# Sixteen residual matrix products: the first matrix taken in pieces, and x_lo last at the start of each later one

## The chip, the cores and the metric

The kernel runs on one core of one Trainium2 chip. The metric is device time in microseconds (us) of one execution. Before the change three runs took 190.83, 191.03 and 191.06 us, with a median of 191.03 us.

## The reference

For each of B = 16 matrices the token picks one of 100 matrices T, and the output is x plus their product:

```
Tb  = T[itok - 1]                           # (16, 512, 512), a token of 0 or below wraps round
out = x + einsum('bij,bjk->bik', Tb, x)     # x: (16, 512, 512), float32
```

## The kernel before

**Numerics.** The residual is folded in: the identity is added to T, so that one product (T + I) x gives the output. TensorE (PE) takes each operand as a rounded part and the rest: `x_hi`, `x_lo`, `Tt_hi`, `Tt_lo` (Tt is T transposed, as PE wants it). Each block product is a sum of three: hi times hi, hi times `x_lo`, and `Tt_lo` times `x_hi`.

**Tiling.** A matrix b has 512 rows, cut in C = 4 row blocks r of 128 and 4 column blocks c of 128. One row block of the output is 12 matmuls of 128x512 in one PSUM bank, so a matrix is 48 matmuls. Matrices alternate between two slots s of every tile. The name (b, r) is used below for row block r of matrix b, and T(b), x(b), y(b) for the three megabytes of matrix b that are moved.

**Work of the engines for a matrix.** SyncE (SP) issues the loads of x (one DMA) and T (four DMAs), and the store of y. GpSimd (POOL) adds the identity to T in SBUF (L166). VectorE (DVE) transposes T in four steps (L390), and subtracts the rounded parts to get `Tt_lo` (L408) and `x_lo` (L401, in halves). ScalarE (ACT) rounds x (L324, in halves) and T (L334), and evicts the finished blocks from PSUM (L339). All of this is in a fixed order on each engine, written out by hand; semaphores tie the engines together. SP's order in the loop is: load x(b+3) once `x_lo` of matrix b+1 is done, load T(b+3), store y(b). ACT begins a matrix by waiting for the store of two matrices before, and only then rounds the next x.

**Matrix 0.** There is nothing to overlap with at the start, so matrix 0 is done otherwise. Its T is loaded in row order (`T0_rows`, four DMAs, one for each r). DVE adds the identity to block r = 0 (L427), POOL to the others (L159). PE transposes each block by matmuls with the identity (L271) into PSUM that the accumulation of matrix 1 does not need yet, ACT rounds it from there (L329), and DVE takes the rest (L408). x(0) is loaded whole by one DMA that ACT issues (L353); ACT rounds its left half, DVE its right half (L423). Before T arrives, PE runs idle matmuls on the identity (`warm_up`, L304): 9 ahead of the first transposes and 3 behind.

**Around matrix 0.** SP issues, in this order: the tokens, the four `T0_rows`, the four parts of T(1), x(1), x(2), T(2) (L207 to L215). DVE's list goes on, behind the rests of blocks (0, 0) and (0, 1): wait for T(1), transposes 0 and 1 of T(1), rest of (0, 2), transposes 2 and 3, rest of (0, 3), rest of (1, 0), both halves of `x_lo` of matrix 1, the three rests left (L433 to L444).

**Row block r = 0 of later matrices** (`stage`, L245 to L257) is taken by halves of x: for the left half 2 products hi, 2 of `Tt_lo`, 2 of `x_lo`, then the same for the right half.

Of the kernel before, what the change touches and what calls it, by code (L numbers as in the profile page):

```python
# [38 lines left out]
def cond_resid_kernel(nc: bass.Bass, x: bass.AP, itok: bass.AP, T: bass.AP, out: bass.AP):  # L39
# [5 lines left out]
    WARM_UP, KEEP_WARM = 9, 3  # L45
# [26 lines left out]
    with ctx:  # L72
# [8 lines left out]
        diagonal_mask = sb("diagonal_mask", [P, P], F32)  # L81
        x_sb = [sb(f"x_sb{s}", [P, C, D], F32) for s in range(SLOTS)]
# [10 lines left out]
        acc_ps = [[ctx.enter_context(nc.psum_tensor(f"acc_ps{s}_{r}", [P, D], F32)) for r in range(C)]  # L93
                  for s in range(SLOTS)]
# [4 lines left out]
        Tt0_ps = [acc_ps[1][r][:].rearrange("p (c m) -> p c m", c=C) for r in range(C)]  # L99
# [40 lines left out]
        def _(pool):  # L140
# [33 lines left out]
        def _(sp):  # L174
# [63 lines left out]
        def _(pe):  # L238
            def product(s, r, c, T_part, x_part, first=False, last=False):
                return nc.tensor.matmul(acc_ps[s][r][:], T_part[s][:, r, c], x_part[s][:, c], start=first, stop=last)  # L240

            def stage(b, s):
                for r in range(C):
                    pe.wait_ge(Tt_hi_ready, b * C + r + 1)
                    if r == 0:  # L245

                        for half in range(HALVES):
                            cs = range(half * HC, (half + 1) * HC)
                            pe.wait_ge(x_hi_ready, b * HALVES + half)
# [6 lines left out]
                            for c in cs:  # L256
# [9 lines left out]

            def transpose_T0(r):

                pe.wait_ge(T0_ready, r + 1)
                for c in range(C):  # L270
                    last = nc.tensor.transpose(Tt0_ps[r][:, c], T0_rows[:, r, c::C], identity[:])  # L271
                last.then_inc(T0_transposed, 1)

            def first_stage():

                pe.wait_ge(Tt_hi_ready, 1)
                for half, ready in enumerate((x_hi_ready, x0_right_hi_ready)):
                    pe.wait_ge(ready, 1)
                    for c in range(half * HC, (half + 1) * HC):
                        product(0, 0, c, Tt_hi, x_hi, first=(c == 0))  # L280
# [4 lines left out]
                for half in range(HALVES):
                    pe.wait_ge(x_lo_ready, half + 1)
                    for c in range(half * HC, (half + 1) * HC):
                        last = product(0, 0, c, Tt_hi, x_lo, last=(c == C - 1))
                last.then_inc(multiplied, 1)
# [184 lines left out]
```

## Time and profile before

| | |
|---|---|
| median of three runs | 191.03 us |
| the profiled execution's own time | 191.01 us |
| its span, first to last instruction | 189.2 us |
| PE busy | 182.9 us (97%) |
| DVE busy | 139.5 us (74%) |
| ACT busy | 100.4 us (53%) |
| bytes moved | 50.40 MB, 266 GB/s over the span |

Times in the rows are microseconds from the span's start; the profiled execution's own time has 1.8 us around the span. In a row of the timeline stand start, duration, engine and line, then the tile written, the tiles read, and how many instructions were merged; in brackets, how long the engine idled before it and who ended the wait. PEld is PE's weight load, SPq and ACTq are the queues that issue DMAs.

### The profile page before, as it was taken

Reading aid. Unit: us, or ns where it says so; the run is one execution under the profiler, and the core shown is the slowest. Engines: PE = TensorE matmul, PEld = TensorE weight load, DVE = VectorE, ACT = ScalarE, POOL = GpSimd, SP = SyncE. Lnnn points to the kernel's source line nnn. Section 1 sums busy time; section 2 is a strip of 40 time slices with the busy share of each in tenths; the row PEclk is TensorE's granted clock in tenths of the full one; section 3 lists DMA queues with packets and bytes.
Section 4 is the critical chain, followed back from the end, with each engine's and each line's share of the span. In section 5 each row is a group of like instructions: output and inputs, shape, how many; then the busy total and the mean of one; then the engine's idle time right before and its main releaser. Section 6 shows DMA issues by size and latency. Waiting matters only on the chain.

```text
span 189.2 us, 2701 instructions
## 1 busy us (share of the span) xinstructions
PE 182.9 (97%) x808; PEld 151.7 (80%) x808; DVE 139.5 (74%) x158; ACT 100.4 (53%) x161; POOL 14.2 (8%) x29
## 2 busy tenths in 40 slices
PE   6799999999999999999999999999999999999992
PEld 6688888888888888888888878888888888888881
DVE  0637989788686968679577796989779696987700
ACT  2325946482845538265282754658284554828421
POOL 4221020201010010100101001010100001010000
PEclk9999999999999999999999999999999999999998
DMA  5899979999999999999999999999999999962173
GB/s 208 286 234 404 201 232 232 402 209 378 225 326 285 231 374 163 361 223 241 349 178 355 236 292 319 237 369 208 395 219 335 285 308 305 265 257 87 52 281 111
DMA packets 37447, 50.40 MB, mean 266 GB/s; under 512 B 1602, under 2 KB 32578, under 8 KB 33474
## 3 DMA queue, kind: packets, MB, share of 16 engines
q1 hardware_dynamic: 37154, 49.16, 97.6%
q10 hardware_dynamic: 288, 1.18, 1.8%
q8 instruction: 2, 0.03, 0.1%
q14 instruction: 3, 0.02, 0.0%
HBM read 33.55 MB, written 16.78 MB: 266 GB/s over the span
## 4 chain that ended last, share of the span: by engine, by line
PE 94%; DMA 2%; SPq 0%; ACT 0%; issue 0%; DVE 0%; DVEq 0%
PE acc_ps L240 92%; DMA T_rows<-in_L_cond_T_dram 2%; PE acc_ps L271 1%; DMA itok_sb<-in_itok_B_dram 1%; PE acc_ps L304 1%; SPq L177 0%; DVE T_rows L427 0%; ACT y_sb L380 0%; ACT y_sb L381 0%; SPq L211 0%; DVEq L425 0%
## 5 line engine op out<-in xcount | busy, mean ns | idle before, releaser
L240 PE MATMUL acc_ps<-x_hi,Tt_hi 128*128 128x512 f32 x256 | 94.9, 392 | 0.0
L240 PE MATMUL acc_ps<-x_lo,Tt_hi 128*128 128x512 f32 x256 | 94.4, 390 | 0.0
L390 DVE STREAM_TRANSPOSE Tt_sb<-T_sb 128x512 f32<-128x512 f32 x60 | 64.8, 1109 | 12.5 <-POOL T_sb L166 12.5
L240 PE MATMUL acc_ps<-x_hi,Tt_lo 128*128 128x512 f32 x256 | 71.2, 390 | 0.0
L240 PEld LDWEIGHTS acc_ps<-x_hi,Tt_hi 128*128 128x128 f32 x256 | 48.4, 190 | 10.3 <-ACT Tt_hi L329 0.4
L240 PEld LDWEIGHTS acc_ps<-x_lo,Tt_hi 128*128 128x128 f32 x256 | 47.9, 188 | 10.3 <-DVE x_lo L401 0.3
L240 PEld LDWEIGHTS acc_ps<-x_hi,Tt_lo 128*128 128x128 f32 x256 | 47.9, 188 | 9.8
L408 DVE TENSOR_TENSOR Tt_lo<-Tt_sb,Tt_hi 128x512 fp32r<-128x512 f32 x60 | 40.4, 677 | 18.9 <-ACT Tt_hi L334 17.1
L334 ACT CAST Tt_hi<-Tt_sb 128x512 fp32r<-128x512 f32 x60 | 37.1, 620 | 32.4 <-DVE Tt_sb L390 32.4
L324 ACT CAST x_hi<-x_sb 128x1024 fp32r<-128x1024 f32 x31 | 32.6, 1052 | 38.9 <-DMA out_dram<-y_sb 35.5
L339 ACT COPY y_sb<-acc_ps 128x512 f32<-128x512 f32 x63 | 36.5, 582 | 5.2 <-PE acc_ps L240 5.1
L401 DVE TENSOR_TENSOR x_lo<-x_sb,x_hi 128x1024 fp32r<-128x1024 f32 x32 | 38.9, 1218 | 0.0
L166 POOL TENSOR_TENSOR T_sb<-T_sb,diagonal_mask 128x128 f32<-128x128 f32 x15 | 9.5, 632 | 148.0 <-DMA T_sb<-in_L_cond_T_dram 148.0
L304 PE MATMUL acc_ps<-identity 128*128 128x128 f32 x24 | 5.7, 427 | 1.5 <-POOL identity L143 1.5
L304 PEld LDWEIGHTS acc_ps<-identity 128*128 128x128 f32 x24 | 5.3, 331 | 1.5 <-POOL identity L143 1.5
L329 ACT CAST Tt_hi<-acc_ps 128x512 fp32r<-128x512 f32 x4 | 2.3, 586 | 6.3 <-PE acc_ps L271 6.3
L423 DVE CAST x_hi<-x_sb 128x1024 fp32r<-128x1024 f32 x1 | 0.7, 694 | 5.6 <-DMA x_sb<-in_x_dram 5.6
L271 PE MATMUL acc_ps<-identity,T_rows 128*128 128x128 f32 x16 | 3.0, 319 | 1.3 <-DVE T_rows L427 1.3
L408 DVE TENSOR_TENSOR Tt_lo<-acc_ps,Tt_hi 128x512 fp32r<-128x512 f32 x4 | 2.7, 666 | 2.0 <-ACT Tt_hi L329 2.0
L271 PEld LDWEIGHTS acc_ps<-identity,T_rows 128*128 128x128 f32 x16 | 2.6, 208 | 1.8 <-DVE T_rows L427 1.6
L159 POOL TENSOR_TENSOR T_rows<-T_rows,identity 128x128 f32<-128x128 f32 x3 | 2.5, 834 | 4.9 <-DMA T_rows<-in_L_cond_T_dram 4.8
L324 ACT ACT_TABLE_LOAD x1 | 1.3, 1283 | 1.1 <-PEq L463 1.1
(11 smaller groups left out, 3.6 us busy)
## 6 DMA issues: line engine op xcount, KB each, us to landing
T_sb<-in_L_cond_T_dram SPq DMA_DIRECT2D x60, 256.0 KB, 8.3
x_sb<-in_x_dram SPq DMA_DIRECT2D x15, 1024.0 KB, 8.9
out_dram<-y_sb SPq DMA_DIRECT2D x15, 1024.0 KB, 10.8
x_sb<-in_x_dram ACTq DMA_DIRECT2D x1, 1024.0 KB, 4.8
T_rows<-in_L_cond_T_dram SPq DMA_DIRECT2D x4, 256.0 KB, 3.9
out_dram<-y_sb SPq DMA_DIRECT2D x3, 256.0 KB, 3.5
out_dram<-y_sb SPq DMA_DIRECT2D x1, 128.0 KB, 2.1
out_dram<-y_sb ACTq DMA_DIRECT2D x1, 128.0 KB, 2.3
```

What stands on the lines that cost most here:

```text
L159: nc.gpsimd.tensor_tensor(own, own, identity[:], ALU.add).then_inc(T0_ready, 1)
L166: nc.gpsimd.tensor_tensor(own_diagonal(s), own_diagonal(s), mask, ALU.add).then_inc(T_ready, 1)
L240: return nc.tensor.matmul(acc_ps[s][r][:], T_part[s][:, r, c], x_part[s][:, c], start=first, stop=last)
L271: last = nc.tensor.transpose(Tt0_ps[r][:, c], T0_rows[:, r, c::C], identity[:])
L304: nc.tensor.matmul(acc_ps[1][C - 1][:, 0:P], identity[:], identity[:], start=True, stop=True)
L324: nc.scalar.copy(x_hi[s][:, cs], x_sb[s][:, cs]).then_inc(x_hi_ready, 1)
L329: nc.scalar.copy(Tt_hi[0][:, r], Tt0_ps[r]).then_inc(Tt_hi_ready, 1)
L334: nc.scalar.copy(Tt_hi[s][:, r], Tt_sb[:, r]).then_inc(Tt_hi_ready, 1)
L339: nc.scalar.copy(y_sb[s][:, r], acc_ps[s][r][:]).then_inc(y_ready, 1)
L390: nc.vector.transpose(Tt_sb[:, r].rearrange("p c (a h) -> p h c a", a=BLK), T_sb[s][:, r::C].rearrange("p h (n c) -> p h c n", n=BLK)).the ...
L401: nc.vector.tensor_tensor(x_lo[s][:, cs], x_sb[s][:, cs], x_hi[s][:, cs].bitcast(F32), ALU.subtract).then_inc(x_lo_ready, 1)
L408: nc.vector.tensor_tensor(Tt_lo[s][:, r], whole, Tt_hi[s][:, r].bitcast(F32), ALU.subtract).then_inc(Tt_lo_ready, 1)
```

## The change

It takes matrix 0 in smaller pieces. x(0) is loaded in halves: the left half by ACT, the right half by SP, behind block r = 0 of T(0) and ahead of blocks 1 to 3. Blocks c = 1, 2, 3 of row block 0 are transposed as soon as they have landed, block c = 0 (which holds the diagonal) after the identity was added; ACT rounds c = 1, then c = 2 and 3, then c = 0. The 12 products of row block 0 are put in the order in which their operands come. The right half of x(0) is rounded half by ACT, half by DVE. The idle matmuls read a zeroed tile of their own, 11 ahead of the transposes and none behind. PSUM is one tile of four banks for each slot, and the transposed blocks of T(0) lie elsewhere in it: r = 0 spread over the four banks of slot 1, r = 1 in the last bank of slot 0. PE waits once more ahead of (0, 3) for the rest of (0, 1). In `stage`, r = 0 of every later matrix now takes 4 products hi, 4 of `Tt_lo`, then the `x_lo` of the left half and of the right half. POOL no longer waits for DVE's addition to block 0.

The diff, cut to its core:

```
-    WARM_UP, KEEP_WARM = 9, 3
+    WARM_UP = 11
+        def Tt0_ps(r):
+            if r == 0:
+                return acc_ps[1][:, :, 0:P]
+            bank = acc_ps[0][:, C - 1] if r == 1 else acc_ps[1][:, r - 1]
+            return bank.rearrange("p (c m) -> p c m", c=C)
...
-            pool.wait_ge(T0_ready, 1)
             for r in range(1, C):
                 pool.wait_ge(T0_loaded[r], MOVED)
...
             for r in range(C):
                 sp.dma_start(T0_rows[:, r], T_rows[t, :, r].rearrange("o m j -> (o m) j")
                              ).then_inc(T0_loaded[r], 16)
+                if r == 0:
+                    sp.dma_start(x_sb[0][:, halves(1)], x_rows[0, :, halves(1)]).then_inc(x0_right_loaded, 16)
...
             def stage(b, s):
                         for half in range(HALVES):
-                            cs = range(half * HC, (half + 1) * HC)
                             pe.wait_ge(x_hi_ready, b * HALVES + half)
-                            for c in cs:
+                            for c in range(half * HC, (half + 1) * HC):
                                 product(s, r, c, Tt_hi, x_hi, first=(c == 0))
-                            pe.wait_ge(Tt_lo_ready, b * C + r + 1)
-                            for c in cs:
-                                product(s, r, c, Tt_lo, x_hi)
+                        pe.wait_ge(Tt_lo_ready, b * C + r + 1)
+                        for c in range(C):
+                            product(s, r, c, Tt_lo, x_hi)
+                        for half in range(HALVES):
                             pe.wait_ge(x_lo_ready, b * HALVES + half + 1)
...
             def first_stage():
+                pe.wait_ge(T0_loaded[0], MOVED)
+                for c in (1, 2, 3):
+                    transpose_first_block(c)
+                pe.wait_ge(T0_ready, 1)
+                transpose_first_block(0)
+                pe.wait_ge(x_hi_ready, 1)
+                pe.wait_ge(Tt0_hi_parts_ready, 1)
+                product(0, 0, 1, Tt_hi, x_hi, first=True)
+                pe.wait_ge(x_lo_ready, 1)
+                product(0, 0, 1, Tt_hi, x_lo)
                 pe.wait_ge(Tt_hi_ready, 1)
+                product(0, 0, 0, Tt_hi, x_hi)
+                product(0, 0, 0, Tt_hi, x_lo)
+                pe.wait_ge(Tt_lo_ready, 1)
+                product(0, 0, 1, Tt_lo, x_hi)
+                product(0, 0, 0, Tt_lo, x_hi)
+                pe.wait_ge(x0_hi_2_ready, 1)
+                product(0, 0, 2, Tt_hi, x_hi)
+                pe.wait_ge(x0_hi_3_ready, 1)
+                product(0, 0, 3, Tt_hi, x_hi)
                 transpose_T0(1)
+                product(0, 0, 2, Tt_lo, x_hi)
+                product(0, 0, 3, Tt_lo, x_hi)
+                pe.wait_ge(x_lo_ready, HALVES)
+                product(0, 0, 2, Tt_hi, x_lo)
+                product(0, 0, 3, Tt_hi, x_lo, last=True).then_inc(multiplied, 1)
...
+                    if r == C - 1:
+                        pe.wait_ge(Tt_lo_ready, 2)
...
+            pe.wait_ge(idle_zeroed, 1)
+            warm_up(WARM_UP)
             pe.wait_ge(identity_ready, 1)
-            warm_up(WARM_UP)
-            transpose_T0(0)
-            warm_up(KEEP_WARM)
             first_stage()
...
-            nc.scalar.dma_start(x_sb[0][:], x_rows[0]).then_inc(x_loaded[0], 16)
+            nc.scalar.dma_start(x_sb[0][:, halves(0)], x_rows[0, :, halves(0)]).then_inc(x_loaded[0], 16)
             act.wait_ge(x_loaded[0], MOVED)
             round_x(0, 0)
-            round_T0(0)
+            act.wait_ge(T0_transposed, 1)
+            nc.scalar.copy(Tt_hi[0][:, 0, 1], Tt0_ps(0)[:, 1]).then_inc(Tt0_hi_parts_ready, 1)
+            act.wait_ge(T0_transposed, 3)
+            nc.scalar.copy(Tt_hi[0][:, 0, 2:4], Tt0_ps(0)[:, 2:4]).then_inc(Tt0_hi_parts_ready, 1)
+            act.wait_ge(T0_transposed, 4)
+            nc.scalar.copy(Tt_hi[0][:, 0, 0], Tt0_ps(0)[:, 0]).then_inc(Tt_hi_ready, 1)
+            act.wait_ge(x0_right_loaded, MOVED)
+            nc.scalar.copy(x_hi[0][:, 2], x_sb[0][:, 2]).then_inc(x0_hi_2_ready, 1)
             round_T0(1)
...
+            nc.vector.memset(idle_operand[:], 0.0).then_inc(idle_zeroed, 1)
+            dve.wait_ge(x_hi_ready, 1)
+            nc.vector.tensor_tensor(x_lo[0][:, halves(0)], x_sb[0][:, halves(0)], x_hi[0][:, halves(0)].bitcast(F32),
+                                    ALU.subtract).then_inc(x_lo_ready, 1)
             dve.wait_ge(identity_ready, 1)
             dve.wait_ge(T0_loaded[0], MOVED)
             nc.vector.tensor_tensor(own, own, identity[:], ALU.add).then_inc(T0_ready, 1)
-            rest_of_x(None, 0, 0)
+            dve.wait_ge(Tt0_hi_parts_ready, 2)
             rest_of_T(0, 0, 0, from_sb=False)
-            rest_of_x(None, 0, 1)
+            dve.wait_ge(x0_right_loaded, MOVED)
+            nc.vector.tensor_copy(x_hi[0][:, 3], x_sb[0][:, 3]).then_inc(x0_hi_3_ready, 1)
+            dve.wait_ge(x0_hi_2_ready, 1)
+            dve.wait_ge(x0_hi_3_ready, 1)
+            nc.vector.tensor_tensor(x_lo[0][:, halves(1)], x_sb[0][:, halves(1)], x_hi[0][:, halves(1)].bitcast(F32),
+                                    ALU.subtract).then_inc(x_lo_ready, 1)
             rest_of_T(0, 0, 1, from_sb=False)
             dve.wait_ge(T_ready, 1)
```

## Rows read from the trace of the kernel before

**Rows 1.** The page: busy time of engines; DMA's busy tenths in 40 slices.
```profile
PE 182.9 (97%) x808; PEld 151.7 (80%) x808; DVE 139.5 (74%) x158; ACT 100.4 (53%) x161; POOL 14.2 (8%) x29
...
DMA  5899979999999999999999999999999999962173
```

**Rows 2.** The chain that ended last, in order of time: start, duration, what.
```profile
3.18 3.26 DMA T_rows<-in_L_cond_T_dram
...
6.98 1.13 PE acc_ps L271 x4
...
18.61 167.11 PE acc_ps L240 x736
```

**Rows 3.** Timeline of PE, 0 to 20 us.
```profile
1.50 4.21 PE L304 MATMUL acc_ps<-identity 128*128 128x128 f32 x18 [1.50 <-POOL identity L143]
...
9.04 1.70 PE L240 MATMUL acc_ps<-x_hi,Tt_hi 128*128 128x512 f32 x4
...
12.89 0.39 PE L240 MATMUL acc_ps<-x_hi,Tt_hi 128*128 128x512 f32 x1
...
18.36 1.18 PE L240 MATMUL acc_ps<-x_hi,Tt_lo 128*128 128x512 f32 x4
```

**Rows 4.** Timeline of POOL and DVE, 14 to 24 us.
```profile
14.83 0.53 POOL L166 TENSOR_TENSOR T_sb<-T_sb,diagonal_mask 128x128 f32<-128x128 f32 x1 [3.85 <-DMA T_sb<-in_L_cond_T_dram]
15.39 2.11 DVE L390 STREAM_TRANSPOSE Tt_sb<-T_sb 128x512 f32<-128x512 f32 x2 [2.84 <-POOL T_sb L166]
...
17.40 0.64 DVE L408 TENSOR_TENSOR Tt_lo<-acc_ps,Tt_hi 128x512 fp32r<-128x512 f32 x1
...
20.01 0.64 DVE L408 TENSOR_TENSOR Tt_lo<-acc_ps,Tt_hi 128x512 fp32r<-128x512 f32 x1
...
21.34 2.35 DVE L401 TENSOR_TENSOR x_lo<-x_sb,x_hi 128x1024 fp32r<-128x1024 f32 x2
```

**Rows 5.** Timeline of the issuing queues, 0 to 10 us.
```profile
0.72 0.38 ACTq L353 DMA_DIRECT2D x_sb<-in_x_dram  x1
...
3.76 0.34 SPq L211 DMA_DIRECT2D T_rows<-in_L_cond_T_dram  x1
...
6.36 3.01 SPq L186 DMA_DIRECT2D T_sb<-in_L_cond_T_dram  x4
```

**Rows 6.** Stretches: busy time of each engine, then PEclk, DMA share, GB/s.
```profile
2.40:3.80 1.40, 1.40 (x9) 1.40 (x8) 0.00 (x0) 0.02 (x1) 0.91 (x3) 1.00 0.93 374
...
6.30:7.20 0.90, 0.22 (x1) 0.22 (x2) 0.66 (x2) 0.30 (x1) 0.00 (x0) 1.00 0.68 180
7.20:8.40 1.20, 1.20 (x7) 1.20 (x7) 0.85 (x1) 0.26 (x1) 0.76 (x1) 1.00 0.87 324
8.40:13.00 4.60, 4.60 (x22) 3.99 (x22) 2.52 (x3) 0.91 (x2) 1.75 (x3) 1.00 1.13 225
...
22.00:25.00 3.00, 3.00 (x15) 2.49 (x14) 3.00 (x5) 2.28 (x4) 0.20 (x1) 1.00 0.89 140
...
56.00:103.00 47.00, 47.00 (x209) 38.94 (x208) 35.96 (x41) 25.03 (x41) 2.13 (x4) 1.00 1.12 276
103.00:157.00 54.00, 54.00 (x239) 44.41 (x239) 44.62 (x50) 31.09 (x50) 2.64 (x5) 1.00 1.09 293
```

**Rows 7.** Waits of ACT and of PEld: us in total, times, longest.
```profile
ACT x_hi L324 <- DMA out_dram<-y_sb: 35.5, 13, 3.8
...
PEld acc_ps L240 <- DVE x_lo L401: 0.3, 1, 0.3
```

**Rows 8.** Timeline, 105 to 112 us, the start of matrix 9.
```profile
105.32 1.05 ACT L324 CAST x_hi<-x_sb 128x1024 fp32r<-128x1024 f32 x1 [3.01 <-DMA out_dram<-y_sb]
...
110.23 1.23 DVE L401 TENSOR_TENSOR x_lo<-x_sb,x_hi 128x1024 fp32r<-128x1024 f32 x1
...
111.52 0.30 PEld L240 LDWEIGHTS acc_ps<-x_lo,Tt_hi 128*128 128x128 f32 x2 [0.33 <-DVE x_lo L401]
111.86 0.35 SPq L181 DMA_DIRECT2D x_sb<-in_x_dram  x1
```

More of the change, by code:

```diff
@@ L91, in cond_resid_kernel @@
         y_sb = [sb(f"y_sb{s}", [P, C, D], F32) for s in range(SLOTS)]
[L93 to L94 removed]
+        acc_ps = [ctx.enter_context(nc.psum_tensor(f"acc_ps{s}", [P, C, D], F32)) for s in range(SLOTS)]
         T0_rows = sb("T0_rows", [P, C, D], F32)
         itok_sb = sb("itok_sb", [1, B], itok.dtype)
[L99 removed]
+        def Tt0_ps(r):
[3 more added lines that the diff above has]
+            return bank.rearrange("p (c m) -> p c m", c=C)
         MOVED, T_MOVED = 16, 16 * G
@@ L158, in _ @@
                 own = T0_rows[:, r, r::C]
-                nc.gpsimd.tensor_tensor(own, own, identity[:], ALU.add).then_inc(T0_ready, 1)
+                nc.gpsimd.tensor_tensor(own, own, identity[:], ALU.add).then_inc(T0_rest_ready, 1)
             pool.wait_ge(mask_built, G + 1)
@@ L239, in product @@
             def product(s, r, c, T_part, x_part, first=False, last=False):
-                return nc.tensor.matmul(acc_ps[s][r][:], T_part[s][:, r, c], x_part[s][:, c], start=first, stop=last)
+                return nc.tensor.matmul(acc_ps[s][:, r], T_part[s][:, r, c], x_part[s][:, c], start=first, stop=last)
             def stage(b, s):
@@ L265, in stage, with transpose_first_block @@
                     last.then_inc(multiplied, 1)
+            def transpose_first_block(c):
+                nc.tensor.transpose(Tt0_ps(0)[:, c], T0_rows[:, 0, c::C], identity[:]).then_inc(T0_transposed, 1)
             def transpose_T0(r):
-                pe.wait_ge(T0_ready, r + 1)
+                pe.wait_ge(T0_rest_ready, r)
                 for c in range(C):
-                    last = nc.tensor.transpose(Tt0_ps[r][:, c], T0_rows[:, r, c::C], identity[:])
+                    last = nc.tensor.transpose(Tt0_ps(r)[:, c], T0_rows[:, r, c::C], identity[:])
@@ L272, in transpose_T0 @@
                 last.then_inc(T0_transposed, 1)
             def first_stage():
-                pe.wait_ge(Tt_hi_ready, 1)
[L277 to L280, printed above, removed]
-                transpose_T0(1)
-                pe.wait_ge(Tt_lo_ready, 1)
-                for c in range(C):
-                    product(0, 0, c, Tt_lo, x_hi)
@@ L285, in first_stage @@
[L285 to L289, printed above, removed]
+                pe.wait_ge(T0_loaded[0], MOVED)
[3 more added lines that the diff above has]
+                transpose_first_block(0)
@@ L303, in warm_up @@
                 for _ in range(products):
-                    nc.tensor.matmul(acc_ps[1][C - 1][:, 0:P], identity[:], identity[:], start=True, stop=True)
+                    nc.tensor.matmul(acc_ps[1][:, C - 1, 0:P], idle_operand[:], idle_operand[:], start=True, stop=True)
+            pe.wait_ge(idle_zeroed, 1)
+            warm_up(WARM_UP)
             pe.wait_ge(identity_ready, 1)
-            warm_up(WARM_UP)
-            transpose_T0(0)
-            warm_up(KEEP_WARM)
             first_stage()
@@ L394, in rest_of_x @@
             def rest_of_x(b, s, half):
-                if b is None:
-                    dve.wait_ge(x0_right_hi_ready if half else x_hi_ready, 1)
-                else:
-                    dve.wait_ge(x_hi_ready, b * HALVES + half)
+                dve.wait_ge(x_hi_ready, b * HALVES + half)
                 cs = halves(half)
@@ L406, in rest_of_T @@
                 dve.wait_ge(Tt_hi_ready, b * C + r + 1)
-                whole = Tt_sb[:, r] if from_sb else Tt0_ps[r]
+                whole = Tt_sb[:, r] if from_sb else Tt0_ps(r)
                 nc.vector.tensor_tensor(Tt_lo[s][:, r], whole, Tt_hi[s][:, r].bitcast(F32),
```

22 lines of the change are left out of this document (12 added, 10 removed).

## The prediction

> **What bounds the kernel now.** I read the page first, then the chain, then the first 26 us of the timeline engine by engine, then stretches and waits of the steady part.
>
> The page says PE: 97% busy, with DMA at 9 in nearly all slices as well [rows 1]. So there are two candidates. The chain is PE's alone from 18.61 us on: 736 matmuls in 167.11 us, 0.227 us each [rows 2]. Ahead of that it starts with T(0)'s first block, issued at 3.18 and landed at 6.44, four transposes of 1.13 us, and the first products at 9.04; row block (0, 1) begins at 12.89 [rows 2, 3]. This stretch is what the change works on, and by the chain alone each microsecond saved there would be saved at the end.
>
> The chain hides how near the second candidate is. T(1) has landed and POOL adds to it at 14.83; DVE then works without a real gap: two transposes from 15.39, the rest of (0, 2) from 17.40 to 18.04, ..., both halves of `x_lo` of matrix 1 until 21.34 + 2.35 = 23.69 [rows 4]. PE's products with the rest of (0, 2) start at 18.36 [rows 3]: only 0.32 us after that rest was written. And x(3) may be loaded only when `x_lo` of matrix 1 is done. Until then DMA runs dry: 140 GB/s from 22 to 25 us [rows 6]; it is full afterwards (276 and 293 GB/s over the later stretches, share above 1 [rows 6]).
>
> In the steady part ACT waits 13 times, 35.5 us in all, for the store of two matrices before [rows 7], never for PE. The lead this leaves over PE is used up once: at matrix 9 the store lands at 105.32, ACT rounds x, DVE ends the right half of `x_lo` at 110.23 + 1.23 = 111.46, and PE, which wants it at 111.19, loads at 111.52 after 0.33 us of idling [rows 8]. It is PEld's only wait of that kind [rows 7]. So PE's time from matrix 9 on is pinned to the DMA stream, and the stream is pinned to DVE's list behind T(1).
>
> **The change part by part.** The profiled execution took 191.01 us with a span of 189.2, 1.8 around it; the median is 191.03, so the sum is made against 191.01.
>
> *Start of matrix 0.* The left half of x(0), 0.52 MB, streams from 2.4 us at 374 GB/s [rows 6] and is in by about 4.1; ACT's rounding (1.05 us for a half [rows 8]) ends at 5.2, DVE's `x_lo` (1.18 us, half of 2.35 [rows 4]) at 6.4. Block 0 lands between 5.9 (an estimate: no second half of x beside it) and 6.44. Three transposes start then; the one with the diagonal waits for DVE's addition, queued behind `x_lo`, to about 6.8, where it ended before too. Casts in pieces are not in the trace; each lies between 0 and the 1.05 us of a half. DVE then does the rest of (0, 0), a quarter of x and the right `x_lo`: with 0.64, about 0.4 and 1.18 us from 7.7 on that is 9.9. PE's 12 products need 2.7 us at 0.227. I put the end of row block (0, 0) at 10.8 instead of 12.9: 2.0 us saved, bounds 1.0 (block 0 no earlier, costly pieces) and 2.5. The three idle matmuls that go are part of this. The new idle matmuls need no identity, so begin some 0.5 us earlier, in time that is idle anyway.
>
> *What is late next.* DVE's list from `T_ready` on is unchanged. PE would want the rest of (0, 2) at 18.36 − 2.0 = 16.4, and it is written at 18.04 at the earliest. So of 2.0 us at most 18.36 − 18.04 − 0.05 = 0.27 can pass; PE idles about 2 us there. The 1.0 or 2.5 makes no difference to this. The remaining rows (0, 2) and (0, 3) and matrix 1 meet the same list.
>
> *The issue moved to SP.* The right half of x(0) is one more DMA on SP, ahead of blocks 1 to 3 and T(1). Its issue costs 0.38 us by ACT's row for the same tensor, 3.01 / 4 = 0.75 by the parts of T; the pitch of `T0_rows` is 3.76 − 3.18 = 0.58 [rows 2, 5]. T(1)'s data start at about 8.4, where the rate falls from 324 to 225 GB/s [rows 6], 2.04 us behind its issue at 6.36 [rows 5]; a later issue starts it later. By bytes: the half itself is 0.52 MB / 374 GB/s = 1.4 us in the queue, of which the dip at 180 GB/s from 6.3 to 7.2 [rows 6] takes up 0.9 × (1 − 180/374) = 0.47, leaving 0.93. Bounds 0.38 and 0.93; I take 0.5, just under the pitch, since this address needs no register work. T(1) needs a fixed train of data behind its start, so it lands 0.5 us later: 15.3. Then the rest of (0, 2) is written at 18.54, PE takes it at 18.6, 0.25 us *later* than before, and `x_lo` of matrix 1 ends at 24.2.
>
> *The stream.* x(3) is issued 0.5 us later and the hole in the stream is that much longer. From there the queue does not run dry, so the store that opens matrix 9 lands at 105.8 and `x_lo` is ready at 112.0. PE, 0.25 us late, idles 0.6 us there instead of 0.33. End: 191.01 + 0.5 = 191.5 us.
>
> *x_lo last in r = 0.* Before, the left `x_lo` was wanted after 4 products, the right one after 10; now after 8 and 10. The wait at matrix 9 is for the right one, so nothing changes: 0. At worst the right half of x rounded by ACT is wanted after 2 products instead of 6 (0.9 us earlier), but ACT rounds it in the matrix before. In matrix 1 the rest of (1, 0) gets 0.45 us more room: no wait stood there, so 0.
>
> *The small edits.* New PSUM tile, one more wait ahead of (0, 3) (for a rest long written; behind it on PE only row block (0, 3)), DVE's memset, POOL without its wait for block 0: all end long before what is queued behind them (POOL's own wait is for block 1's landing, which comes later by up to 0.5 and has about 1 us of room). 0, at most 0.1 either way.
>
> **The rivals.**
>
> *B, the shift is absorbed.* PE's 0.25 and the stream's 0.5 vanish in the 0.33 us and in gaps between transfers: 191.0. For it: store landings have slack at most matrices. Against: matrix 9 has none.
>
> *C, faster: T(1) lands earlier.* Place: the queue at 6.3 to 8.4 us. If the right half fills the dip for nothing and the issue costs nothing, T(1) may land up to 0.47 earlier; with the 0.27 that PE can use, 0.7 us: 190.3. It decides at POOL's first addition to T(1): before 14.83, this is the case. For it: the dip is real. Against: SP is one issue longer.
>
> *D, the ring.* Nothing of the dip is used, the whole half stands ahead of T(1): +1.4, 192.4. The Trainium skill (DMA: Bandwidth & Descriptors, "Queues, rings and completion order") says that SP and ACT each own one ring on each of the same 16 DMA engines, and that descriptors are consumed in ring order; by that the half, once beside T's blocks in ACT's ring, now stands in front of them in SP's.
>
> *E, PE slows in its new gap.* The granted clock stands at 1.00 (the 2.4 GHz level) in every stretch [rows 6], yet the four first products took 1.70 us and four later ones 1.18 [rows 3], behind an idle stretch from 1.50 + 4.21 = 5.71 to 6.98. If the 2 us gap brings that pace, the 16 products behind it cost up to (1.70/4 − 0.227) × 16 = 3.2 us more: about 194. Against: after that earlier gap the pace need not have fallen, it may not yet have risen. The Trainium skill (TensorE: Matmul & The Clock Gate, Part 1) says the array is throttled by default and activity releases it, which speaks for the latter at the start and for E in a long gap.
>
> *F, the start is not earlier* (pieces cost what they save): the same gate stands behind, 191.5 as well; it is in the forecast's case.
>
> **How the numbers follow.** A change of 0.2% (0.38 us) is about what can be told from none. Forecast 0.50, between 191.1 and 191.9, of which 0.12 lies within 0.2%; B 0.20; C 0.21; D 0.05; E 0.04. So faster 0.21, same 0.12 + 0.20 = 0.32, slower 0.38 + 0.09 = 0.47. The range goes from C's 190.3 to just under D, 192.3.
>
> **What would show it.** Right: row block (0, 1) starts near 11, PE idles some 2 us ahead of the rest of (0, 2), POOL's addition to T(1) is near 15.3, `x_lo` of matrix 1 ends near 24.2, PE's wait for `x_lo` at matrix 9 has grown to about 0.6. Wrong: T(1) lands at 14.8 or earlier; or the waits at matrix 9 are gone and the end moves by another amount than `x_lo` of matrix 1 does, which would mean that the stream does not carry the shift.

## The result and the profile after

The changed kernel took 197.46 us, the median of four runs (195.12 to 199.19). The kernel before took 190.93 beside it (190.51 to 191.06). The medians are of all runs; every ratio here leaves out the executions in a slower state, over 1.5% above the fastest of the same kernel, which keeps 195.12 and 196.39 of these four and gives a ratio of 1.024, with a 95% interval of 1.0182 to 1.0299 (the medians alone would give 1.034). The forecast was 191.5 within 190.3 to 192.3: right in its sign, and outside its range by more than 5 us.

The profile kept with this result is of the longest of the four executions (span 197.4, granted clock 0.974 on average); in it PE also waits once for `x_lo` near the end, which is taken up under *The stream* below. The rows here are therefore from a second profile of the same kernel, called *again* (197.92 us, span 196.1; median of its four runs 197.23). It is 196.1 − 189.2 = 6.9 us longer than the profiled execution before.

The page of *again*: busy time, then the granted clock and DMA's busy tenths in 40 slices of 4.9 us.

```profile
PE 185.0 (94%) x806; PEld 152.2 (78%) x806; DVE 139.5 (71%) x159; ACT 104.3 (53%) x164; POOL 14.2 (7%) x29
...
PEclk9999759999999999999999999999999999999999
...
DMA  4899999999999999999999999999999999450522
```

PE's busy time grew by 2.1 us against [rows 1], at two entries fewer (one idle matmul), and the clock has a dent in slices 5 and 6. DVE's time has not changed. So the loss is at the start (from 30 to 175 us PE is busy throughout at a clock of 1.00, in both traces), and has one part in which PE waits and one in which it works slowly. The timeline of PE in *again*, 0 to 25 us:

```profile
7.79 0.47 PE L250 MATMUL acc_ps<-x_hi,Tt_hi 128*128 128x512 f32 x1
...
13.11 0.41 PE L250 MATMUL acc_ps<-x_hi,Tt_hi 128*128 128x512 f32 x1
...
22.52 2.07 PE L250 MATMUL acc_ps<-x_hi,Tt_lo 128*128 128x512 f32 x4 [3.65 <-DVE Tt_lo L440]
24.39 0.63 PE L250 MATMUL acc_ps<-x_hi,Tt_hi 128*128 128x512 f32 x1
24.82 0.63 PE L250 MATMUL acc_ps<-x_lo,Tt_hi 128*128 128x512 f32 x1
```

Against [rows 3]: the first products start at 7.79 instead of 9.04, but row block (0, 1) at 13.11 instead of 12.89, so the early start was lost before one row block was done. The rest of (0, 2) is taken at 22.52 instead of 18.36, after 3.65 us of waiting. Behind it the products follow each other at 0.43 us (24.39, 24.82) instead of 0.227. Stretches of *again* (busy time of PE, PEld, DVE, ACT, POOL, then PEclk, DMA share, GB/s):

```profile
4.00:6.00 2.00, 1.53 (x10) 1.34 (x9) 0.59 (x1) 1.04 (x1) 0.00 (x0) 1.00 0.57 152
12.00:14.00 2.00, 2.00 (x11) 1.60 (x11) 0.69 (x1) 1.17 (x2) 0.53 (x1) 1.00 1.23 147
22.60:29.40 6.80, 6.80 (x18) 5.30 (x19) 6.55 (x8) 3.69 (x8) 0.00 (x0) 0.55 1.09 149
```

The same stretches of the kernel before:

```profile
4.00:6.00 2.00, 1.71 (x9) 1.42 (x7) 0.45 (x1) 0.45 (x1) 0.00 (x0) 1.00 0.96 376
12.00:14.00 2.00, 2.00 (x10) 1.67 (x9) 0.55 (x1) 0.59 (x1) 0.00 (x0) 1.00 1.19 239
22.60:29.40 6.80, 6.80 (x32) 5.63 (x30) 6.31 (x8) 4.06 (x7) 1.08 (x1) 1.00 0.86 229
```

Two different things happen to DMA. From 4 to 6 us its engines are half empty (share 0.57, 152 GB/s against 376). From 12 to 14 us they are as busy as before (1.23 against 1.19) and move less (147 against 239 GB/s): there the packets take longer. In the third row the granted clock is 0.55, nearly all of it at 0.50, the 1.2 GHz level, and costs some 6.8 × (1 − 0.55) = 3.1 us, an estimate. The timeline of POOL and DVE in *again* shows what lies between:

```profile
11.02 0.52 POOL L167 TENSOR_TENSOR T_rows<-T_rows,identity 128x128 f32<-128x128 f32 x1 [7.43 <-DMA T_rows<-in_L_cond_T_dram]
...
14.26 0.52 POOL L167 TENSOR_TENSOR T_rows<-T_rows,identity 128x128 f32<-128x128 f32 x1 [1.02 <-DMA T_rows<-in_L_cond_T_dram]
...
19.30 0.52 POOL L174 TENSOR_TENSOR T_sb<-T_sb,diagonal_mask 128x128 f32<-128x128 f32 x1 [4.52 <-DMA T_sb<-in_L_cond_T_dram]
...
19.86 2.06 DVE L425 STREAM_TRANSPOSE Tt_sb<-T_sb 128x512 f32<-128x512 f32 x2 [6.16 <-POOL T_sb L174]
21.81 0.66 DVE L440 TENSOR_TENSOR Tt_lo<-acc_ps,Tt_hi 128x512 fp32r<-128x512 f32 x1
...
25.60 2.35 DVE L433 TENSOR_TENSOR x_lo<-x_sb,x_hi 128x1024 fp32r<-128x1024 f32 x2
```

T(1) has landed at 19.30 instead of 14.83 [rows 4], 4.5 us late, and DVE's list follows it with the old distances. The sum for *again*: PE's rest of (0, 2) 22.52 − 18.36 = 4.2 late, 3.1 for the clock, less the 0.33 of matrix 9 [rows 7, 8], which is no wait any more: 7.0, where the spans differ by 6.9. What is left to find out is why T(1) came 4.5 us late where 0.5 was forecast, and whether the two steps behind it are causes.

### The profile page after: what moved, and what is told of

Its sections match the earlier page's. It is cut to its first block, busy times and chain, and to the rows that moved or that the text cites. A ratio compares the mean times of both kernels' runs of the same rounds, so it can differ in the third digit from the quotient of the medians.

```text
span 197.4 us, 2705 instructions
## 1 busy us (share of the span) xinstructions
PE 185.7 (94%) x806; PEld 152.6 (77%) x806; DVE 139.8 (71%) x159; ACT 101.8 (52%) x164; POOL 11.9 (6%) x29
## 4 chain that ended last, share of the span: by engine, by line
DMA 39%; PE 16%; DVE 14%; SPq 14%; issue 12%; ACT 2%; POOL 0%; DVEq 0%; ACTq 0%
DMA out_dram<-y_sb 33%; PE acc_ps L250 16%; SPq L194 12%; DVE x_lo L433 6%; DMA T_sb<-in_L_cond_T_dram 6%; DVE Tt_sb L425 6%; DVE Tt_lo L440 3%; ACT Tt_hi L362 2%; SPq L219 1%; DMA itok_sb<-in_itok_B_dram 1%; SPq L185 1%; SPq L222 0%; POOL T_sb L174 0%; DVEq L438 0%; SPq L189 0%
## 5 line engine op out<-in xcount | busy, mean ns | idle before, releaser
L250 PE MATMUL acc_ps<-x_hi,Tt_lo 128*128 128x512 f32 x256 | 70.2, 396 | 4.5 <-DVE Tt_lo L440 4.5
L250 PEld LDWEIGHTS acc_ps<-x_lo,Tt_hi 128*128 128x128 f32 x256 | 48.8, 191 | 11.2 <-DVE x_lo L433 1.1
L433 DVE TENSOR_TENSOR x_lo<-x_sb,x_hi 128x1024 fp32r<-128x1024 f32 x30 | 36.6, 1224 | 0.0
L174 POOL TENSOR_TENSOR T_sb<-T_sb,diagonal_mask 128x128 f32<-128x128 f32 x15 | 8.1, 538 | 152.4 <-DMA T_sb<-in_L_cond_T_dram 152.4
L333 PE MATMUL acc_ps<-idle_operand 128*128 128x128 f32 x22 | 4.3, 382 | 1.0 <-DVE idle_operand L454 1.0
L333 PEld LDWEIGHTS acc_ps<-idle_operand 128*128 128x128 f32 x22 | 4.1, 293 | 1.0 <-DVE idle_operand L454 1.0
L456 DVE TENSOR_TENSOR x_lo<-x_sb,x_hi 128x1024 fp32r<-128x1024 f32 x1 | 1.2, 1225 | 4.4 <-ACT x_hi L352 4.4
L284 PEld LDWEIGHTS acc_ps<-identity,T_rows 128*128 128x128 f32 x12 | 1.8, 205 | 1.2 <-POOL T_rows L167 1.1
L167 POOL TENSOR_TENSOR T_rows<-T_rows,identity 128x128 f32<-128x128 f32 x3 | 1.6, 528 | 9.7 <-DMA T_rows<-in_L_cond_T_dram 9.7
```

Of the source, the lines that this page charges most:

```text
L174: nc.gpsimd.tensor_tensor(own_diagonal(s), own_diagonal(s), mask, ALU.add).then_inc(T_ready, 1)
L250: return nc.tensor.matmul(acc_ps[s][:, r], T_part[s][:, r, c], x_part[s][:, c], start=first, stop=last)
L284: last = nc.tensor.transpose(Tt0_ps(r)[:, c], T0_rows[:, r, c::C], identity[:])
L333: nc.tensor.matmul(acc_ps[1][:, C - 1, 0:P], idle_operand[:], idle_operand[:], start=True, stop=True)
L433: nc.vector.tensor_tensor(x_lo[s][:, cs], x_sb[s][:, cs], x_hi[s][:, cs].bitcast(F32), ALU.subtract).then_inc(x_lo_ready, 1)
```

## The experiments

The theory: the right half of x(0) is no longer moved in the first 5 us, all of T lands later for it, DVE's list passes this on to PE, and PE's clock falls in the wait. Rivals: the half delays T because it stands ahead of it in SP's ring; the end is set by the stream of later loads and not by PE's wait; other edits do it. "T(1)" is always the start of POOL's addition to T(1), [rows 4]. A ratio is to the kernel before on the same chip, with its 95% interval. Where nothing else is said, the short diff is against the changed kernel.

### again, before_again: how far the traces repeat

> The changed kernel once more, with a profile of its own. In the first profile T(1) landed 5.5 us later than before (POOL's addition at 20.34 against 14.83), because DMA packets of 3 to 14 us were slow. Theory (the slow stretch belongs to the kernel): T(1) again lands at 18 to 21, the time is 195 to 199. Rival (it was a disturbance of that one execution): T(1) lands near 15.3 as forecast and the time is near 191.5.

> The kernel before, unchanged, for a second profile: how far T(1)'s landing (14.83) and the rates of 4 to 6 us (376 GB/s) and 12 to 14 us (239 GB/s) vary between executions. Theory: within 1.5 us and 15%, so the 4.5 to 5.5 us and 143 to 156 GB/s of the changed kernel are its own. Rival: they vary as widely as that in this kernel too.

*again*: 197.23 us, ratio 1.0262 (1.0187 to 1.0337), T(1) at 19.30, against 20.34 in the profile kept with the result. *before_again*: one execution, 190.66 us, T(1) at 14.89 against 14.83. So T(1)'s landing repeats within 0.1 us before the change and within about 1 us after it.

### right_by_act, whole_x, only_halves, right_last: where the right half is moved

```
right_by_act: - sp.dma_start(x_sb[0][:, halves(1)], ...)          (behind T0 block 0)
              + nc.scalar.dma_start(x_sb[0][:, halves(1)], ...)   (behind the left half)
whole_x:      the same, as one nc.scalar.dma_start(x_sb[0][:], x_rows[0])
only_halves:  the kernel before, with the right half issued by SP behind T0 block 0, DVE rounding it later
right_last:   - if r == 0:
              + if r == C - 1:    (SP issues the right half behind block 3)
```

> The changed kernel, but the right half of x(0) is issued by ACT directly behind the left half, so SP's ring holds no x(0). Theory (the half stands ahead of blocks 1 to 3 and T(1) in SP's ring, and this makes T(1) late): T(1) lands near 14.8 again and the time falls to 190.5 to 192. Rival (splitting the transfer in rows of 4 KB, on either ring, slows the stream): T(1) stays at 18 or later, the time at 194 or more.

> The changed kernel with x(0) loaded whole by ACT again, everything else of the change kept. Theory (the DMA edit alone does the harm): T(1) lands near 14.8, PE's row block (0, 0) still ends 1 us or more earlier than before, and the time is 190.5 to 191.2, as the rest of (0, 2) still gates PE. Rival (compute edits do the harm): 194 or more.

> The kernel before with one edit: x(0) in halves, the right one by SP behind block 0 (DVE rounds it as before, after the left x_lo). Theory (the DMA edit alone does the harm): T(1) lands 3 to 5 us later than 14.8 and the time rises to 194 to 198. Rival (the harm is in the compute edits, such as idle matmuls, the PSUM layout or the order of products): within 0.5 us of the kernel before plus the 0.5 us of one more issue, 191 to 191.6.

> The changed kernel, with the right half of x(0) still on SP but behind block 3 of T(0), directly ahead of T(1). Theory (any 0.5 MB of x(0) ahead of T(1) in SP's ring makes it late): T(1) still lands at 17 or later, 194 us or more. Rival (what hurts is the half between block 0 and block 1, where blocks 1 to 3 are held up as well): blocks 1 to 3 land as before (7.6 to 9.8 us), T(1) near 15.5, time 191 to 192.5.

| | us (range) | ratio | T(1) | GB/s, 4 to 6 us |
|---|---|---|---|---|
| right_by_act | 191.7 (191.3 to 193.08) | 1.0026 (0.999 to 1.0062) | 16.39 | 333 |
| whole_x | 191.8 (190.37 to 193.03) | 1.0002 (0.9963 to 1.0041) | 16.10 | 357 |
| only_halves | 194.0 (192.31 to 200.41) | 1.0081 (1.0037 to 1.0124) | 17.30 | 172 |
| right_last | 195.22 (193.22 to 195.88) | 1.0206 (1.0122 to 1.029) | 17.68 | 171 |

With the half given back to ACT the loss is gone from the time, and the other edits together are worth nothing that can be measured there. T(1) is not quite back: it is 1.6 and 1.3 us later than before, and PE takes the rest of (0, 2) at 19.68 and 19.41 instead of 18.36. In *whole_x* the loads are issued as before, so this part comes from other edits; which one, no run shows.

The half's place alone, put into the kernel before, costs 0.8% (1.8% in *only_halves_2* below). In that trace it is not T(1) that holds PE: the rest of (0, 2) is taken at 21.26 without a wait for it. PE has lost its time ahead of that, waiting 2.1 us for block 0 (1.6 before) and 1.2 for block 1 (nothing before), and working at a granted clock of 0.50 from 12 to 14 us; row block (0, 1) starts at 15.76 instead of 12.89. So with the old order of matrix 0 the late half costs by another path. Behind block 3 (*right_last*) the half frees blocks 1 to 3 (POOL starts on them from 8.29 on instead of 11.02), but T(1) is still 2.9 us late and now PE waits 3.3 us for the half itself.

### right_first: standing in front, but moved early

```
+ sp.dma_start(x_sb[0][:, halves(1)], ...)   (SP's first but one, ahead of the wait for the tokens)
- sp.dma_start(x_sb[0][:, halves(1)], ...)   (behind T0 block 0)
```

> The changed kernel with the right half of x(0) on SP, but issued first of all, before the wait for the tokens, so that it streams beside the left half from 2.5 us on and stands ahead of everything in SP's ring. Theory (what hurts is timing: the half is no longer moved in the first 5 us while SP cannot issue yet, so the DMA engines run at half share from 4 to 6 us and all of it comes later): 4 to 6 us is full again (330 GB/s or more), T(1) lands at 15 to 16.5, time 191 to 192.5. Rival (standing ahead in SP's ring is what hurts): T(1) at 17.5 or later, 194 or more.

191.38 us (190.54 to 194.74), ratio 1.001 (0.9971 to 1.0049). Stretches, and PE's timeline, of *right_first*:

```profile
4.00:6.00 2.00, 2.00 (x10) 1.81 (x9) 0.24 (x1) 1.04 (x1) 0.00 (x0) 1.00 1.00 347
12.00:14.00 2.00, 2.00 (x12) 1.66 (x11) 0.47 (x1) 0.59 (x1) 0.00 (x0) 1.00 1.25 218
```

```profile
15.28 0.54 POOL L174 TENSOR_TENSOR T_sb<-T_sb,diagonal_mask 128x128 f32<-128x128 f32 x1 [3.83 <-DMA T_sb<-in_L_cond_T_dram]
...
18.58 1.20 PE L249 MATMUL acc_ps<-x_hi,Tt_lo 128*128 128x512 f32 x4 [0.91 <-DVE Tt_lo L439]
```

The half is in SP's ring, ahead of all of T. T(1) is 0.45 us late and the time is that of before. So the place in the ring is not what costs most; the hole from 4 to 6 us is, and here it is filled (347 GB/s). SP issued T(1) 0.5 us earlier here than before (5.85 instead of 6.36), so the place in the ring can be worth up to about 1.0 us, 0.45 of it net. As the cause of 4.5 us the ring falls. The Trainium skill (DMA: Bandwidth & Descriptors, "Queues, rings and completion order") says that on each DMA engine descriptors are consumed in ring order. These rows do not contradict that.

### late_T1, ungated, early_x_lo: DVE's list as the gate

```
late_T1 (kernel before):  + sp.wait_ge(T0_transposed, 2)    ahead of load_T(picked(1), 1)
ungated (right_by_act):   DVE: + rest_of_T(0, 0, 2) ahead of dve.wait_ge(T_ready, 1), + rest_of_T(0, 0, 3) behind transpose(1, 0)
                          ACT: round_T0(3) ahead of the wait for x(1)
early_x_lo (ungated):     DVE: both halves of x_lo of matrix 1 ahead of transposes 2 and 3 of T(1); ACT: round_T(1, 1, 0) ahead of round_x(1, 1)
```

> The kernel before with one edit: SP waits for the second block's transposes (11.2 us in the profile) before it issues T(1), and so all loads behind it. Nothing of matrix 0 is changed. Theory (the landing of T(1) sets the end through DVE's list, one for one, and PE's clock falls in the wait it makes): T(1) lands 3 to 5 us later than 14.8, and the time rises by that much less 0.3, plus up to 3 us where the clock falls: 194 to 199. Rival (the stream catches up, a late T(1) is hidden and the loss came from the edits in matrix 0): under 192.5.

> The kernel with both halves of x(0) issued by ACT, and besides the rest of (0, 2) ahead of DVE's wait for T(1), the rest of (0, 3) behind the first transpose, and ACT's rounding of (0, 3) ahead of its wait for x(1). This takes away the gate which the prediction put ahead of (0, 2). If the stream is what pins the end (the prediction's view): PE reaches matrix 1 about 1 us earlier, but waits for x_lo by as much in matrix 1 or 9, and the time stays within 0.4 us of right_by_act's 191.7. If PE sets the end: 1 us or more faster, 190.7 or less.

> A try at a faster kernel, on top of ungated: DVE does both halves of x_lo of matrix 1 before transposes 2 and 3 of T(1), ACT rounds the first block of T(1) between the halves of x(1). So x(3) can be issued about 2 us earlier and the hole in the DMA stream near 23 to 25 us closes. If the stream's restart and PE's gate together bound the end: PE's wait for x_lo in matrix 1 goes, 190.2 or less (1 us or more under before). If either is not it: 191 to 193 as in ungated.

*late_T1* issues T(1), and the loads that SP has behind it, 5.3 us later (11.64 instead of 6.36 [rows 5]) and changes nothing of matrix 0. It took 199.4 us (197.26 to 202.66; 191.53 for the kernel before). Its profiled execution took 197.66: T(1) at 19.93, 5.1 us late, and the span 195.8, 6.6 us longer. Its chain and its PE:

```profile
19.93 0.53 POOL T_sb L166
...
22.54 0.57 DVE Tt_lo L410
...
```

```profile
23.15 2.07 PE L242 MATMUL acc_ps<-x_hi,Tt_lo 128*128 128x512 f32 x4 [4.33 <-DVE Tt_lo L410]
25.02 0.63 PE L242 MATMUL acc_ps<-x_hi,Tt_hi 128*128 128x512 f32 x1
25.45 0.63 PE L242 MATMUL acc_ps<-x_lo,Tt_hi 128*128 128x512 f32 x1
```

So a late T(1) by itself, with no half moved, gives the wait, the slow pace behind it, and the loss: these two steps are shown to follow here from a late T(1). (The slow pace does not always come; the last section has a trace without it.)

*ungated* took 192.96 us, ratio 1.0135 (1.0077 to 1.0192), though in its trace (191.97 us) PE reached the rest of (0, 2) at 17.87. PEld then waited 1.2 us for `x_lo` of matrix 1 and DMA moved 64 GB/s from 24 to 26 us (86 before): the gate was moved, from the rest of (0, 2) to `x_lo`, which now came later. *early_x_lo* mends that: 332 GB/s in this stretch, no wait for `x_lo`, 191.45 us, ratio 0.9977 (0.9944 to 1.0011). The end of its chain (of an execution of 189.66 us), where PE begins its 736 products 1.2 us earlier than the 18.61 of [rows 2]:

```profile
17.42 166.91 PE acc_ps L248 x736
```

### filled: the clock

```
+ if r == 2:
+     warm_up(18)      (ahead of PE's wait for the rest of (0, 2))
```

> The changed kernel with 18 idle matmuls (about 3.9 us at full pace) on the idle tile in PE's wait ahead of the rest of (0, 2). T(1) stays late. Theory (of the 6 us lost, 5 are the late T(1) and 2 to 3 are PE's half clock behind its 4 us of idling): the clock stays at 1.00 from 13 us on and the time falls by 2 to 3 us, to 194 to 195. Rival (the DMA stream behind the late T(1) sets the end, whatever PE does): the clock stays up and the time does not move, 196 to 197.5, while PE's wait for x_lo in a later matrix grows by what was saved.

195.97 us (195.09 to 196.59), ratio 1.0263 (1.0207 to 1.0319). Stretch, chain and PE's timeline of *filled*:

```profile
22.60:29.40 6.80, 6.59 (x33) 5.39 (x32) 6.80 (x9) 6.27 (x10) 0.00 (x0) 1.00 1.01 155
```

```profile
23.52 167.14 PE acc_ps L250 x736
```

```profile
19.12 4.18 PE L335 MATMUL acc_ps<-idle_operand 128*128 128x128 f32 x36
23.52 1.19 PE L250 MATMUL acc_ps<-x_hi,Tt_lo 128*128 128x512 f32 x4 [0.21 <-DVE Tt_lo L442]
24.55 0.40 PE L250 MATMUL acc_ps<-x_hi,Tt_hi 128*128 128x512 f32 x1
```

With the wait filled by idle matmuls the clock stays at 1.00 and 33 matmuls fit where *again* has 18. In this execution PE starts 1.0 us later than in *again* and ends 196.1 − 194.2 = 1.9 earlier, so the clock is worth 2.9 us in these two traces. The medians don't settle it: 195.97 against 197.23, but the same ratio, perhaps because T(1) comes at another time in each execution. The Trainium skill (TensorE: Matmul & The Clock Gate, Part 1) says that the array is throttled by default and activity releases it; these two traces agree (0.55 behind the empty wait, 1.00 behind the filled one). *filled* tells of the stream too: PE is 23.52 − 18.36 = 5.2 us later than before, the span 5.0 longer, and the 736 products take 167.14 us as in [rows 2]. In this trace the end follows PE's start alone.

### x_lo_last: the new order of r = 0

```
the kernel before, with the new order of r = 0 in stage, and no other edit
```

> The kernel before with one edit: r = 0 of later matrices takes 4 products hi, 4 of Tt_lo and then the x_lo of both halves. The prediction put this at nothing: within 0.4 us of the kernel before. Rival (x_hi of the right half or the rest is now late, or the left x_lo was the bound): over 0.4 us either way, with a new wait of PEld at the start of a matrix.

191.24 us (189.98 to 194.37), ratio 1.0013 (0.9977 to 1.0048), T(1) at 14.99: nothing, as forecast.

### only_halves_2, halves_tile, idle_identity, late_left_lo, pool_waits: the other 2 us of T(1)

*only_halves* has T(1) at 17.30, the changed kernel at 19.30 to 20.34. Some other edit makes up the difference.

```
only_halves_2:  only_halves once more
halves_tile:    only_halves + idle_operand = sb(...)   (unused: it moves the other tiles' addresses)
idle_identity:  the idle matmuls read identity again, 9 of them; no idle_operand
late_left_lo:   DVE adds the identity to block 0 ahead of the left x_lo, not behind it
pool_waits:     + pool.wait_ge(T0_ready, 1)            (as before the change)
```

> The kernel before with x(0) in halves, the right one by SP behind block 0, a second time. In its first profile blocks 1 to 3 landed at 10.0 to 12.0 us and T(1) at 17.2, while in three profiles of the changed kernel they landed at 11.0 to 14.2 and 19.2 to 20.3. Theory (some compute edit costs the DMA engines another 2 to 3 us): T(1) at 16.5 to 18 again, 12 to 14 us at about 200 GB/s. Rival (chance between executions): T(1) at 19 or later in this one.

> The same with the idle tile of 512 bytes per partition allocated, and not used, so that every later tile lies 512 bytes higher in SBUF as in the changed kernel. Theory A (the place of the tiles in SBUF slows DMA's packets at 11 to 14 us): T(1) lands at 19 or later, 12 to 14 us at 150 to 175 GB/s. Theory B (the work of the engines does): T(1) stays at 16.5 to 18.

> The changed kernel with its idle matmuls on the identity again (9, once that is built) and no idle tile. Theory A (the place of the tiles): T(1) lands at 16.5 to 18 and the time falls to 193 to 195. Theory B (the work of the engines around block 0): T(1) at 19 to 20.5, 195 to 199. Theory C (the earlier idle matmuls themselves): as A.

> The changed kernel, with DVE adding the identity to block 0 before it takes the left x_lo, as in the kernel before; so DVE is idle from 5.4 us until block 0 lands. Theory (DVE's subtraction at 5.4 to 6.6 us costs the DMA engines descriptors or bandwidth: their share is 0.35 to 0.58 at 5.0 to 5.5 us in the changed kernel and 0.65 to 0.73 in the DMA edit alone): the share at 5.0 to 5.5 rises to 0.65 or more, T(1) lands at 17 to 18.5. Rival: T(1) at 19 to 20.6 as before, and it is another compute edit.

> The changed kernel with POOL's wait for the addition to block 0 put back. Theory (POOL's early wait on the landing of block 1 matters): T(1) at 17 to 18.5. Rival: T(1) at 19 to 20.6; then neither DVE's order nor POOL's wait is it, and what makes blocks 1 to 3 slow beyond the DMA edit stays open.

| | POOL waits for block 0's addition | T(1) | GB/s, 12 to 14 us | us (two runs) | ratio |
|---|---|---|---|---|---|
| only_halves_2 | yes | 18.20 | 203 | 195.24 | 1.0176 (1.0091 to 1.0261) |
| halves_tile | yes | 17.83 | 209 | 197.18 | 1.0277 (1.0196 to 1.0359) |
| idle_identity | no | 20.58 | 138 | 196.05 | 1.0218 (1.0148 to 1.0288) |
| late_left_lo | no | 20.60 | 139 | 192.83 and 202.67 | none |
| pool_waits | yes | 17.33 | 216 | 195.22 | 1.0225 (1.0102 to 1.0349) |

A stretch and POOL's timeline of *pool_waits*:

```profile
12.00:14.00 2.00, 2.00 (x10) 1.56 (x9) 0.69 (x1) 1.11 (x2) 0.52 (x1) 1.00 1.22 216
```

```profile
10.16 1.42 POOL L168 TENSOR_TENSOR T_rows<-T_rows,identity 128x128 f32<-128x128 f32 x2 [6.56 <-DMA T_rows<-in_L_cond_T_dram]
...
17.33 0.53 POOL L175 TENSOR_TENSOR T_sb<-T_sb,diagonal_mask 128x128 f32<-128x128 f32 x1 [4.34 <-DMA T_sb<-in_L_cond_T_dram]
```

The idle tile, the idle operand and DVE's order are cleared as causes of T(1)'s landing: T(1) stays where it was (for DVE's order in the one trace of *late_left_lo*, of its execution of 202.67 us). The wait that POOL lost is not. Put back alone, it brings T(1) from 19.30 to 17.33 (20.60 in *late_left_lo*, beside it on the same chip), and the rate from 12 to 14 us from 147 to 216 GB/s at the same busy share. Over all traces with the half behind block 0, four with this wait have T(1) at 17.3 to 18.2, five without it (the one of the result, again, filled, idle_identity, late_left_lo) at 19.3 to 20.6. So the edit goes with the landing; why a POOL that waits at once for a landing should slow the packets is open, and no run here shows it. The edit was run alone only once; *right_last* lacks the wait too and has T(1) at 17.68, with the half elsewhere. The time gained is less sure than the landing: 195.22 in two runs, against 195.97 to 197.46 in the medians of the kernels without it (*late_left_lo*, with one run at 192.83 and one at 202.67, left aside), and the ratio of 1.0225 is not below the 1.024 of the changed kernel by more than its interval. Nor does T(1) alone tell the time: *halves_tile* has T(1) at 17.83 in an execution of 198.24 us.

### early_right_first: a version that is faster than both

```
right_first with the orders of DVE and ACT of ungated and early_x_lo
```

> A try at a faster kernel: the changed kernel with the right half of x(0) issued by SP first of all, and with the orders of early_x_lo on DVE and ACT. T(1) near 15.3 as in right_first, the hole at 24 to 26 us closed as in early_x_lo. If both help: 189.5 to 190.5, faster than the kernel before by 0.5% or more. If the steady part's stream takes it back: within 0.3% of the kernel before.

190.94 us in the median (189.39 to 197.23), 191.91 for the kernel before beside it: ratio 0.9919 (0.9883 to 0.9954), faster by 0.8%. The one trace is of a long execution (196.89 us): T(1) at 15.11 and 354 GB/s from 4 to 6 us, but 103 GB/s from 24 to 26 us, so the hole that was to be closed there is not, and PE waits 6.4 us for `x_lo` in later matrices. With the half moved early and the list behind T(1) reordered, the kernel is a little faster; by which step the gain reaches the end, this trace does not show.

## Why the prediction was wrong

*The issue moved to SP* is the term that failed: 0.5 us with bounds of 0.38 and 0.93, where T(1) came 4.5 us late in *again* and 5.5 in the profile kept with the result. It is made of two parts. About 2.5 to 3.4 us come from the half's place (T(1) at 17.3 to 18.2 with POOL's wait, 14.83 before). The step asked how much later SP issues T(1), and how long the half takes at 374 GB/s. The first is nothing: T(1) is issued at 6.42 against 6.36 [rows 5], since SP came to block 0 at 2.96 instead of 3.18 [rows 2]. SP's queue in *again*:

```profile
2.96 0.40 SPq L219 DMA_DIRECT2D T_rows<-in_L_cond_T_dram  x1
3.40 0.60 SPq L222 DMA_DIRECT2D x_sb<-in_x_dram  x1
4.20 1.39 SPq L219 DMA_DIRECT2D T_rows<-in_L_cond_T_dram  x3
6.42 3.01 SPq L194 DMA_DIRECT2D T_sb<-in_L_cond_T_dram  x4
```

The second was asked at the wrong time. Before, the half went with the whole x, issued at 0.72 [rows 5], and filled the engines up to 6 us; issued at 3.40, it leaves them half empty there: (376 − 152) × 2 us = 0.45 MB less. If it is made up where T's rows move, at the 225 GB/s of [rows 6], that is 0.45 / 0.225 = 2.0 us, and 0.52 / 0.225 = 2.3 for the whole half: an estimate, a little short of what the traces have. So the bounds were drawn at the pace of a stretch in which the half no longer moved. *right_first* is the test of this: there the half moves early again, and T(1) is 0.45 us late, where 0.5 was forecast.

*The small edits* failed in one of their parts: "POOL without its wait for block 0" stood at 0, at most 0.1. In the traces it goes with 2.0 us of T(1)'s landing with the half behind block 0. Its mechanism was not in the prediction at all and is open now.

*What is late next* was right: PE takes the rest of (0, 2) just behind DVE, T(1) + 3.2 us (19.30 to 22.52, 15.28 to 18.58 in *right_first*; 14.83 to 18.36 before). In *right_first*, where T(1) comes at 15.28, close to the 15.3 of the forecast, PE takes it at 18.58, where 18.6 stood. `x_lo` last at 0 was right too (*x_lo_last*).

*The start* was wrong by more than its bounds. Row block (0, 1) was to start near 11, 1.0 to 2.5 us earlier than 12.89; it started at 13.11. The first products were earlier by 1.25, but block 1, which POOL had from 7.64 on before, came to it at 11.02. POOL before, and PEld's waits in *again* (us in total, times, longest):

```profile
7.64 1.35 POOL L159 TENSOR_TENSOR T_rows<-T_rows,identity 128x128 f32<-128x128 f32 x2 [4.05 <-DMA T_rows<-in_L_cond_T_dram]
```

```profile
PEld acc_ps L250 <- DVE Tt_lo L440: 4.3, 2, 3.8
PEld acc_ps L284 <- POOL T_rows L167: 1.8, 1, 1.8
```

The second line is what the early start ran into. The prediction weighed the landing of block 1 for POOL's sake, with about 1 us of room, and not for PE, which now wanted the block 2 us earlier. With the loads early again, in *right_first*, row block (0, 1) starts at 11.89, 1.0 us earlier than before: the lower bound of the forecast.

*The stream* was wrong as well. The wait at matrix 9 was to grow to 0.6; there is none in *again*, *filled* and *right_first*, and the end moves with PE's start. ACT's waits fit that: before, ACT waited 35.5 us for stores [rows 7]; in *again* it waits mostly for PE.

```profile
ACT y_sb L367 <- PE acc_ps L250: 52.8, 45, 3.1
ACT x_hi L352 <- DMA out_dram<-y_sb: 10.7, 11, 1.9
```

A wait of 0.33 us at one matrix was no sign that PE was pinned for good. `x_lo` of matrix 1 does hold PE where PE comes early enough for it: 1.2 us in *ungated*. The stream can still hold PE later. In four traces of long executions PEld waits for `x_lo` past 85 us: 1.1 us in the one kept with the result (at 163.17), 5.2 in *halves_tile*, 4.8 in *late_left_lo*, 6.4 in *early_right_first*. The waits of the first two:

```profile
PEld acc_ps L250 <- DVE x_lo L433: 1.1, 1, 1.1
```

```profile
PEld acc_ps L245 <- DVE x_lo L406: 5.2, 6, 1.5
```

In *halves_tile* these are six matrices from 114.68 us on, the first of them matrix 9, much as the prediction had it. So the link that it named exists, but only in some executions; what makes the stream fall behind in them is open.

*The rivals.* In B the shift is absorbed and in C T(1) is early; it was 4.5 us late, and nothing absorbed it. In F the start is not earlier, which came true for row block (0, 1), but F shares the forecast's price and with it the term that failed. D had its price from the ring; *right_first* leaves the ring up to about 1.0 us. E named what happened behind the wait, at up to 3.2 us and a chance of 0.04; it is 3.1 by the granted clock, and 2.9 against *filled*. Its price was right for these long waits and its chance too low; behind the 2.13 us of *pool_waits* the 736 products take 168.73 us, which is 1.6 more than in *filled*. Its gap was reckoned at 2 us, and a late T(1) lengthens the gap: D and E stood as rivals in the text, and a late T(1) and the slow clock are one chain on the chip.

## What to carry to other kernels

When a load is moved to a later place, look first at the stretch that it leaves: if nothing else can fill the DMA engines there, its bytes come back later, at the pace of the stretch in which they then stand. A longer wait of PE can cost twice, once as the wait and again in slow products behind it, as in *again* and *late_T1*, so the two belong in one case of a forecast. A gate that is taken away should be followed to the next one in the same engine's list before a saving ahead of it is counted.

## What was not expected of the hardware

A change on POOL that moves no data went with a lower pace of SP's loads: 147 GB/s without the wait and 216 with it from 12 to 14 us, at busy shares of 1.23 and 1.22. The granted clock fell behind a shorter wait of PE too, and stayed up behind a longer one. PE in *pool_waits*:

```profile
20.57 1.83 PE L251 MATMUL acc_ps<-x_hi,Tt_lo 128*128 128x512 f32 x4 [2.13 <-DVE Tt_lo L441]
22.20 0.63 PE L251 MATMUL acc_ps<-x_hi,Tt_hi 128*128 128x512 f32 x1
22.62 0.63 PE L251 MATMUL acc_ps<-x_lo,Tt_hi 128*128 128x512 f32 x1
```

The products go at 0.42 us each behind 2.13 us of waiting, the pace that *again* has behind 3.65. In *idle_identity* PE waits 3.01 us, and the products behind go at 0.23 us:

```profile
23.80 1.19 PE L247 MATMUL acc_ps<-x_hi,Tt_lo 128*128 128x512 f32 x4 [3.01 <-DVE Tt_lo L436]
24.83 0.39 PE L247 MATMUL acc_ps<-x_hi,Tt_hi 128*128 128x512 f32 x1
25.06 0.40 PE L247 MATMUL acc_ps<-x_lo,Tt_hi 128*128 128x512 f32 x1
```

There the granted clock is 1.00 from 23.8 to 28 us, and had been 0.57 from 12 to 16 us, behind a wait of only 1.48 us. So the length of a wait did not by itself tell whether the clock fell.
